# A GpSimd memset no longer waits for VectorE's first normalized tiles

## The edit

GpSimd's part of the latent-projection stage loses its first wait, which was for VectorE's four normalized tiles. The memsets, their order and all else stay as they were.

```diff
@@ -2050,7 +2050,6 @@
 
     def pool(self, e):
         ops = self.operands
-        e.wait_ge(self.xn_by_dve, 4)
         e.memset(self.vals[:], 0.0).then_inc(self.vals_clear, 1)
         e.wait_ge(self.vals_clear, 1)
         e.memset(self.vals[:, :, :, HD:HD + 1], 1.0).then_inc(self.vals_clear, 1)
```

## What the kernel has to compute

```python
def rmsnorm(x, w):
    rms = jax.lax.rsqrt(jnp.mean(x * x, axis=-1, keepdims=True) + EPS)
    return w * rms * x

def attention(x, kv_d_w, q_d_w, k_u_w, v_u_w, q_u_w, rope_k_w, rope_q_w, o_w):
    b, s, _ = x.shape
    kv_d = x @ kv_d_w
    q_d = x @ q_d_w
    k_p = (kv_d @ k_u_w).reshape(b, s, NH, RD)
    q_p = (q_d @ q_u_w).reshape(b, s, NH, RD)
    v = (kv_d @ v_u_w).reshape(b, s, NH, HD)
    k_r = (x @ rope_k_w).reshape(b, s, NH, RD)
    q_r = (q_d @ rope_q_w).reshape(b, s, NH, RD)
...
    scores = jnp.where(causal[None, None], scores, jnp.finfo(scores.dtype).min)
    probs = jax.nn.softmax(scores, axis=-1)
    out = jnp.einsum('bhqk,bkhd->bqhd', probs, v).reshape(b, s, H)
    return out @ o_w
...
h = x + attention(rmsnorm(x, ln1_w), kv_d_w, q_d_w, k_u_w, v_u_w, q_u_w, rope_k_w, rope_q_w, o_w)
```

## The kernel as it stood

| | us |
|---|---|
| time before, median of 3 (lowest, highest) | 2023.39 (2016.0, 2026.55) |
| profiled execution, its own time | 2016.0 |
| profiled execution, span of the core | 2014.3 |
| PE busy | 1745.5 (87%) |
| DVE busy | 1535.4 (76%) |
| ACT busy | 1279.2 (64%) |
| POOL busy | 595.0 (30%) |

### Its profile

How to read it: one execution, slowest core, us unless ns; L and a number is a source line. 1 busy time by engine, 2 the same in 40 slices (tenths; PEclk the granted TensorE clock), 3 DMA queues, 4 the chain that set the end, 5 groups by cost and what they waited for, 6 DMA issues and landing times. The chain is left out here.

```text
span 2014.3 us, 32211 instructions
## 1 busy us (share of the span) xinstructions
PE 1745.5 (87%) x10498; PEld 1208.2 (60%) x10498; DVE 1535.4 (76%) x3465; ACT 1279.2 (64%) x2904; POOL 595.0 (30%) x1150
## 2 busy tenths in 40 slices
PE   4989799999998987878888988877777799987998
PEld 3558444444443775666677866666666355546787
DVE  6765889999993669999977799998446688826554
ACT  2543378777876437999866699997533388865111
POOL 2003122222222035444554345544134022224200
PEclk9999699999999988788899988888888599997999
DMA  3464133333310100000000000000025333110001
GB/s 116 137 197 63 32 65 65 65 65 65 65 34 16 56 1 1 1 1 1 1 1 1 1 1 1 1 1 1 1 82 145 80 65 65 34 63 8 1 1 42
DMA packets 36134, 82.54 MB, mean 41 GB/s; under 512 B 9600, under 2 KB 11776, under 8 KB 34944
## 3 DMA queue, kind: packets, MB, share of 16 engines
q1 hardware_dynamic: 35968, 80.48, 16.4%
HBM read 52.79 MB, written 27.26 MB: 40 GB/s over the span
## 5 line engine op out<-in xcount | busy, mean ns | idle before, releaser
L1035 ACT ACTIVATE probs<-pss 128x512 f32<-128x512 f32 (+3 forms) x1152 | 482.0, 496 | 131.7 <-PE pss L998 130.7
L1063 DVE TENSOR_REDUCE negmax<-px 128x2 f32<-128x1024 f32 (+2 forms) x480 | 507.0, 1113 | 51.8 <-PE px L979 48.3
L998 PE MATMUL pss<-queries,keys 64*128 64x512 f32 (+3 forms) x1152 | 296.6, 396 | 9.2 <-ACT probs L1035 5.6
L1569 POOL TENSOR_SCALAR rp<-sw,tau 128x256 f32<-128x256 f32 x576 | 273.8, 504 | 64.7 <-DVE st L1715 57.6
L979 PE MATMUL px<-keys,queries 63*128 63x512 f32 (+3 forms) x1152 | 270.7, 429 | 13.9 <-DVE negmax L1063 13.8
L1112 POOL TENSOR_SCALAR_AFFINE_SELECT probs<-probs 128x512 f32<-128x512 f32 x192 | 120.4, 635 | 531.5 <-ACT probs L1035 531.5
L998 PEld LDWEIGHTS pss<-queries,keys 64*128 64x128 f32 x1152 | 168.2, 190 | 155.0 <-ACT probs L1035 135.4
L1397 PE MATMUL pt<-ident,sw 128*128 128x128 f32 x768 | 158.4, 346 | 113.3 <-ACT sw L1480 72.1
L1012 PE MATMUL po<-probs,vals 128*32 128x512 f32 (+3 forms) x2304 | 246.4, 503 | 0.5 <-POOL probs L1112 0.2
L1468 ACT ACTIVATE ra<-sw,neg 128x256 f32<-128x256 f32 x576 | 243.4, 516 | 1.6 <-DVE neg L1691 1.6
L1412 PE MATMUL pss<-again,sw 128*128 128x256 f32 x1024 | 238.4, 396 | 0.0
(11 more groups left out here) (355 smaller groups left out, 2572.1 us busy)
## 6 DMA issues: line engine op xcount, KB each, us to landing
queries<-rec_q SPq DMA_DIRECT2D x96, 128.0 KB, 3.5
keys<-rec_k SPq DMA_DIRECT2D x96, 128.0 KB, 3.6
queries<-rec_q SPq DMA_DIRECT2D x96, 64.0 KB, 3.5
keys<-rec_k SPq DMA_DIRECT2D x96, 64.0 KB, 3.5
rec_q<-fs SPq DMA_DIRECT2D x16, 256.0 KB, 4.3
rec_k<-fs SPq DMA_DIRECT2D x16, 256.0 KB, 4.5
rec_q<-vals SPq DMA_DIRECT2D x16, 256.0 KB
rec_k<-vals SPq DMA_DIRECT2D x16, 256.0 KB
```

The lines of the kernel that those rows point to most:

```text
L998: e.matmul(tl.pss[scores % 3][:, 512 - width:512], ops.ks[p][at:at + STACK + 1, tile, j * P:(j + 1) * P], ops.qs[p][at:at + STACK + 1, til ...
L1035: e.activation(tl.probs[arg][:, w, :], tl.pss[scores % 3][:, 512 - width:512], ACT.Exp).then_inc(self.exp_made, 1)
L1063: e.tensor_reduce(out, from_px, X_AXIS, ALU.max, negate=True).then_inc(self.x_read, 1)
L1569: x = e.tensor_scalar(self.rp[rp % 6][:, :, h], self.view(g, q)[:, h, :], -BIG, self.tau[c][:, 2 * q + h:2 * q + h + 1], ALU.min, ALU.max)
```

## Expected

The stage's start was taken as bound by alternating transposes, ScalarE copies and VectorE subtractions, not GpSimd. Holding VectorE out moves the first subtraction from 1476.30 to 1481.3 us: 2023.4 + 5 = about 2028 us, range 2017 to 2036.

## On the chip

Run time went up by 0.52%.

| | before | after |
|---|---|---|
| time, median (lowest, highest), us | 2021.53 (2016.0, 2026.55) | 2032.74 (2029.74, 2035.56) |
| ratio of the times, 95% interval | | 1.0052 (1.0039 to 1.0066) |
| profiled execution, span, us | 2014.3 | 2028.1 |
| DVE busy, us | 1535.4 | 1545.7 |
| from the first normalized tile's start to the down projection's, us | 6.85 | 15.44 |

The kernel is slower by 0.52%, by the interval 7.9 to 13.3 us of 2021.53 us. The table's medians are of six executions each; the ratio fits the median of all 23 executions of the changed kernel, 2032.08 us. The profiled spans differ by 13.8 us, but 3.8 us of that lie ahead of the stage (VectorE's first normalization starts at 1477.16 instead of 1473.39 us), where the program is unchanged.

A forecast was written before the change was run, and what follows sets the result against it.

The forecast's parts named there:

- The likeliest size: At the latent-projection stage's start, the memset holds VectorE out for 6.92 us: +5 us on the chain, given 0.6.
- The gain forecast as zero: GpSimd's value-tile clearing starts 1.2 us sooner but gains nothing, as GpSimd later idles 4.62 us before its first addition.
- Who comes first: At the stage's start, VectorE's first normalization starts at 1473.39 us and the memset asks about 0.1 us later.
- the memset can also get in between back-to-back instructions: Memset gets in behind VectorE's first normalization for 6.92 us; the opposite, VectorE keeping its place, leaves 2023.4 us.
- The mis-sized term: VectorE held out 6.92 us; the other three normalizations, 0.27 us apart, end near 1481.3 us: +5 us.
- The sum: First subtraction moves from 1476.30 to 1481.3 us, +5 us on the chain: 2023.4 + 5 = about 2028 us.
- Being shut out behind all four clears: Rival at the stage's start: VectorE waits behind all four GpSimd clears, about 11.1 us, near 2032.5 us; no own chance given.

## Afterwards

### Why the forecast was right on the cause and low on the size

The forecast was 2028 us within 2017 to 2036: GpSimd's early memset shuts VectorE out of its normalizations, for +5 us. Measured was 2032.74 us, ratio 1.0052 to the kernel before (1.0039 to 1.0066). The direction and the range held, but the range, 19 us wide, asked for little. The likeliest size was less than half of the 11.2 us between the medians, and the shift was also given as most likely within half a per cent, which it just passed.

**Main cause, shown.** A GpSimd memset holds out VectorE's SBUF-to-SBUF tensor_scalar for as long as it runs. With the wait gone, the first normalized tile took 7.04 us instead of 0.35, and the four together 11.51 instead of 1.14 us. The stage's first transposes wait for them. When the four were written as tensor_tensor instructions, the wait still gone and the memset still first, they took 1.43 us, the stage took 80.7 us as before the change (90.0 us with it), and the ratio was 1.0012 (0.9997 to 1.0026). The forecast leaned on a rule of the Trainium skill, which stands in "SBUF — State Buffer", section "Who interferes with whom": a VectorE instruction in a two-port mode and a GpSimd instruction exclude each other for a whole instruction, while a tensor_tensor with both inputs in SBUF meets only GpSimd's reads. This case's traces agree, with 7.04 us for the held tensor_scalar against 0.42 us for a tensor_tensor beside the same 6.92 us memset.

**The gain forecast as zero.** It was said that GpSimd's earlier finish is worth nothing, since in the kernel before it later waits 4.62 us for its first rotary addition. In the run with the tensor_tensor form that wait grew to 5.89 us and the stage took 80.7 us, as before. The step held.

**Who comes first, missed.** The memset was expected about 0.1 us behind VectorE's first instruction, so that the first tile would be made, transposed and copied during the hold. It came 0.03 us ahead (1477.13 and 1477.16 us), so the first tile was late too, and TensorE sat idle 7.78 us. With the wait put back behind the first memset, the four tiles were done 7.8 us in, where the forecast had them (7.9), but the first subtraction began 8.6 us in: 0.7 us more. That the memset can also get in between back-to-back instructions was right: with GpSimd waiting for one tile, two tiles were made, the next took 7.09 us, and the down projection started 13.87 us in.

**The mis-sized term.** The sum held VectorE out for the first memset alone and let the other three normalizations run together to the end; +5 us was all. Being shut out behind all four clears, about 2032.5 us, was named as a rival, and its +9.1 us is close to the 9.3 us by which the stage grew. That 2032.5 also meets the measured 2032.74 us is in part luck: it was added to 2023.4 us, and the kernel before has its median at 2021.53. Nor was VectorE shut out all the way. It made its tiles in the gaps, the first beside the 6.92 us memset (7.04 us), the second through two memsets of 0.56 and 1.85 us (2.41 us), the third beside the last (1.97 us), and the fourth freely (0.33 us). With the wait put back behind the first memset, the four tiles took 7.82 us and the down projection started 12.63 us in, against 15.44 us with all four memsets free and 6.85 us before. So the first memset costs 5.8 us there, where the sum had 5, and the other three 2.8 us that the sum lacked.

**What was left out.** The granted clock was 0.50 instead of 0.66 over the first 5 us of the query projections; from the down projection to the next stage's third memset it took 74.60 instead of 73.86 us. The other runs pair the two likewise: 0.50 with 74.7 us where only the first memset was free, 0.66 with 73.8 and 73.9 us where GpSimd waited for one tile and in the tensor_tensor form. A late start alone does not bring the lower clock. With GpSimd waiting for one tile the down projection started 13.87 us in, later than the 12.63 us with only the first memset free; but there TensorE had transposed two tiles ahead of the hold, while in the two runs at 0.50 it had stood idle until the held first tile. What lowers the clock is not shown beyond that. Up to the down projection and behind it together, 8.6 + 0.7 = 9.3 us are the stage's. The timed interval, 7.9 to 13.3 us, holds that; the 1.9 us between it and the 11.2 us of the medians are not resolved, as single executions of the kernel before alone spread over 10.5 us.

**What stays open.** The tensor_scalar and tensor_tensor forms differ in the operation and in the rate. From 256 elements a partition here to 1536 in the first stage, a tensor_scalar from SBUF to SBUF grows from 0.35 to 0.95 us, 0.47 ns for each further element, and a tensor_tensor from 0.42 to 1.75 us, 1.04 ns each. The operation by itself is not what decides. In an earlier stage of the kernel before, VectorE runs tensor_scalars that read PSUM, and four of them lie beside GpSimd instructions that run back to back (the view of VectorE's line in ns, then both timelines):

```profile
L1733 DVE TENSOR_SCALAR xt<-pz,gs,bs x32: 394/402/410, 713.9 to 1106.7; 128x128 f32<-128x128 f32 x32
```

```profile
713.92 1.46 DVE L1733 TENSOR_SCALAR xt<-pz,gs,bs 128x128 f32<-128x128 f32 x4 [3.68 <-SPq L2467]
```

```profile
712.65 3.62 POOL L1552 TENSOR_SCALAR xn<-vals,hop_mean,hop_scale 128x256 f32<-128x256 f32 x3
```

None of the 32 takes over 0.41 us, though GpSimd's instructions there last 1.2 us each. They run at the single rate: 0.40 us for 128 elements, and 0.53 us for 256 in another stage, about 1 ns for each further element. An input in SBUF doesn't decide either, as the tensor_tensor has both of its inputs there. What is left is the double rate, but that is argued and not shown: no run has a single-rate tensor_scalar from SBUF to SBUF beside a memset.

### What to carry to other kernels

A wait that seems to order nothing may keep a GpSimd instruction out of VectorE's way: before deleting it, look at what VectorE runs in the freed stretch, and count every GpSimd instruction queued there, not only the longest. A tensor_scalar of 0.35 us can be held for a whole 6.92 us memset, so such memsets belong behind it, or the VectorE work in a form that isn't held (0.42 us here). In a trace the hold shows as a VectorE instruction grown from 0.35 to 7.04 us and as busy time, not as a wait.

### What the runs showed of the hardware that was not expected

The two engines do not simply take turns. The second normalized tile was held through two memsets in a row, of 0.56 and 1.85 us, and took 2.41 us; with GpSimd waiting for one tile, the fourth took 2.40 us beside the same two. The third tile there shows that a place in a row of ready instructions doesn't protect either: the memset started 0.47 us into the row of four, and that tile took 7.09 us. Why VectorE gets in behind one memset and not behind another is not shown. The hold costs GpSimd almost nothing in turn; the memsets after the first took 0.56, 1.85 and 1.94 us beside the held instructions, and 0.55, 1.86 and 1.80 us without any.
